# A transformer block on one core: down weights prepared in the FFN, first loads whole, head outputs ahead of half of the projections

### Which function is being tuned?

```python
# x: 2 x 1024 x 256, 16 heads of 128, FFN width 704 with quantised weights, all float32
mod = (_silu(L0_c) @ L0_wmod).reshape(2, 6, 1, -1)
sa, ca, ga, sb, cb, gb = (mod[:, i] for i in range(6))
# ga and gb are kept at least 0.25 away from zero
h = _layernorm(x) * (1 + ca) + sa
q, k, v = split_heads(h @ w_qkv)                    # 16 heads
probs = softmax(q @ k.T / sqrt(128))
x = x + ga * (merge_heads(probs @ v) @ w_o)
h = _layernorm(x) * (1 + cb) + sb
W = (wq - 128.0) * scale[:, None]                   # for gate, up and down
x = x + gb * ((silu(h @ W_gate.T) * (h @ W_up.T)) @ W_down.T)
```

### What does the change do?

The three banks of down weights are transposed, copied and split in the first FFN block, behind gate and up of its parts 0, 1 and 3, instead of in the last pair; the first down product waits for the splits. In the set-up the q and k weights of both heads are loaded whole, behind the second block of x, instead of the first head's ahead of it and the second's behind it. The first pair's first outputs are no longer written by ScalarE straight into `attn`; GpSimd clears these tiles in step 15 and adds both heads, one add more for each of eight tiles. The gate columns are made in step 3 instead of 5. In all pairs the head outputs come ahead of the projection in the steps that hold the first half of a projection block.

```diff
-        FFN_AT = dict(enumerate((6, 7, 16, 22, 24, 30, 8, 14, 16)))
-        ZERO_AT = {24: (QT - 1, 13, 4), 31: (13, 16, 6)}
+        FFN_AT = dict(enumerate((6, 7, 16, 22, 24, 30)))
+        ZERO_AT = {15: (0, 9, 2), 24: (9, 13, 4), 31: (13, 16, 6)}
+        DOWN_AT = {0: FFN_GU, 1: FFN_GU + 1, 3: FFN_GU + 2}
-        GCOL_AT, GSP_AT, GATE_AT = 5, 7, (10, 11)
+        GCOL_AT, GSP_AT, GATE_AT = 3, 7, (10, 11)
...
@@ sync: first loads
-            for w in range(2):
-                load_wqk(0, w, wqk0_in)
             load_x(1)
             for w in range(2):
-                load_wqk(1, w, wqkv_in)
+                load_first(w, wqkv_in)
             load_x(2)
             load_x(3)
-            sp.dma_start(wraw[:, 2, :, :], qkv_v[2, :, :, 0:2 * DH]).then_inc(wv_in, 16)
+            load_first(2, wv_in)
...
@@ gpsimd: y_add
-                if i == 0 and not (isinstance(n, int) and n < QT):
-                    pool.wait_ge(attn_zero, len(ZERO_AT))
+                if i == 0:
+                    pool.wait_ge(attn_zero, 1 if isinstance(n, int) and n < QT else len(ZERO_AT))
...
-                if isinstance(n, int) and n < QT:
-
-                    nc.gpsimd.tensor_tensor(attn[:, t, :], attn[:, t, :], scaled[:, D:2 * D], ALU.add)\
-                      .then_inc(y_added, 2)
-                    return
...
@@ scalar: split_wqk
-                if isinstance(p, int) and p == a == 0:
-                    act.wait_ge(wqk0_in, 32)
-                else:
-                    act.wait_ge(wqkv_in, p * 48 + 32)
+                act.wait_ge(wqkv_in, p * 48 + 32)
...
@@ scalar: y_scale
-                begins = isinstance(n, int) and n < QT
-                if begins and i == 0:
-
-                    act.wait_ge(hT_lo, NB * DC)
-                    act.wait_ge(ffnw_mm, FFN_Y)
...
-                    to = attn[:, b * QT + i, :] if begins and a == 0 else out[:, a * D:(a + 1) * D]
...
@@ scalar: the FFN
+                    if nb == 0 and k in DOWN_AT:
+                        ffn_weights_hi(DOWN_AT[k])
...
@@ tensor: pair
                     run_scores(t, j % 2, t % 2)
...
+                    if half:
+                        project()
                     phase, ms = y_matmuls(t, last)
...
                             run_y(y_count(p, phase), m // YM, m % YM, 1 - phase)
+                    if half == 0:
+                        project()
...
@@ tensor: gate_up and run_down
                     last.then_inc(gu_mm, 1)
+                    if nb == 0 and k in DOWN_AT:
+                        run_ffn_transposes(DOWN_AT[k])
...
                     pe.wait_ge(y_direct, QT - YP)
+                    pe.wait_ge(ffnw_split, len(ffn_banks))
...
@@ vector: the FFN
                     if nb == 0:
+                        if k in DOWN_AT:
+                            ffn_split(DOWN_AT[k])
                         if k == 0:
```

More of the change, by code:

```diff
@@ L222, in adaln_block @@
         wmod0_in, wmod1_in, wmodg_in = [sem(f"wmod0_in{n}") for n in range(2)], sem("wmod1_in"), sem("wmodg_in")
-        wqk0_in, wqkv_in, wv_in, wo_in = sem("wqk0_in"), sem("wqkv_in"), sem("wv_in"), sem("wo_in")
+        wqkv_in, wv_in, wo_in = sem("wqkv_in"), sem("wv_in"), sem("wo_in")
         stored = sem("stored")
@@ L290, in adaln_block, with ffn_of @@
         FFN_Y = DC
-        FFN_AT = dict(enumerate((6, 7, 16, 22, 24, 30, 8, 14, 16)))
-        ZERO_AT = {24: (QT - 1, 13, 4), 31: (13, 16, 6)}
[L294 to L298, removed]
-        GCOL_AT, GSP_AT, GATE_AT = 5, 7, (10, 11)
-        assert len(ffn_banks) == len(FFN_AT) and DC == 2
+        FFN_AT = dict(enumerate((6, 7, 16, 22, 24, 30)))
+        ZERO_AT = {15: (0, 9, 2), 24: (9, 13, 4), 31: (13, 16, 6)}
+        DOWN_AT = {0: FFN_GU, 1: FFN_GU + 1, 3: FFN_GU + 2}
+        def ffn_of(t, first):
+            return next((k for k, at in FFN_AT.items() if at == t and first), None)
+        GCOL_AT, GSP_AT, GATE_AT = 3, 7, (10, 11)
+        assert len(ffn_banks) == len(FFN_AT) + len(DOWN_AT) and DC == 2
         XNT_AT = {0: (2, (0, 1)), 1: (3, (0,)), 2: (3, (1,))}
@@ L327, in gu_bank, with through_misc @@
             return four[2 * ((n + 1) % 2) + half]
-        def through_misc(t, first, last):
+        def through_misc(t, first):
             if not first and t < QT:
                 return FFN_GU
-            ks = range(FFN_Y, FFN_GU) if first else range(FFN_GU, len(FFN_AT)) if last else ()
+            ks = range(FFN_Y, FFN_GU) if first else ()
             return max((k + 1 for k in ks if FFN_AT[k] < t), default=0)
@@ L369, in load_x, with load_first @@
                 sp.dma_start(x[:, t:t + TB, :], x_v[t // QT, :, t % QT:t % QT + TB, :]).then_inc(x_in[n], 16)
-            def load_wqk(a, w, signal):
-                head = slice(a * DH, (a + 1) * DH)
-                sp.dma_start(wraw[:, w, :, head], qkv_v[w, :, :, head]).then_inc(signal, 16)
+            def load_first(w, signal):
+                sp.dma_start(wraw[:, w, :, :], qkv_v[w, :, :, 0:2 * DH]).then_inc(signal, 16)
             wmod_v = wmod_d.rearrange("(c p) n -> p c n", p=P)
@@ L695, in y_scale @@
                 out = ysc[:, ysc_at(i), :] if out is None else out
-                begins = isinstance(n, int) and n < QT
-                if begins and i == 0:
-                    act.wait_ge(hT_lo, NB * DC)
-                    act.wait_ge(ffnw_mm, FFN_Y)
                 for a in range(2):
-                    to = attn[:, b * QT + i, :] if begins and a == 0 else out[:, a * D:(a + 1) * D]
-                    last = nc.scalar.activation(to, bank[:, a * D:(a + 1) * D], ACT.Copy,
+                    last = nc.scalar.activation(out[:, a * D:(a + 1) * D],
+                                                bank[:, a * D:(a + 1) * D], ACT.Copy,
                                                 scale=colsum[:, 2 * b + a, i:i + 1])
@@ L724, in wvT_hi, with ffn_weights_hi @@
                 nc.scalar.activation(wvTh[:, :, :, :], misc[:, :], ACT.Copy).then_inc(wvo_hi, 1)
+            def ffn_weights_hi(k):
+                rows, cols, hi, _ = ffn_views(ffn_banks[k])
+                act.wait_ge(ffnw_mm, k + 1)
+                nc.scalar.activation(hi, ffn_psum(k)[0:rows, 0:cols], ACT.Copy).then_inc(ffnw_hi, 1)
             def tile_sums(t):
@@ L756, in pair @@
                         hT_block(0, *HT_AT[t])
-                    k = ffn_of(t - 1, first, last)
+                    k = ffn_of(t - 1, first)
                     if k is not None:
-                        rows, cols, hi, _ = ffn_views(ffn_banks[k])
-                        act.wait_ge(ffnw_mm, k + 1)
-                        nc.scalar.activation(hi, ffn_psum(k)[0:rows, 0:cols], ACT.Copy).then_inc(ffnw_hi, 1)
+                        ffn_weights_hi(k)
                     if last or t not in (BEHIND - 1, BEHIND):
@@ L1035, in run_mvo, with run_ffn_transposes @@
                 last.then_inc(wvo_mm, 1)
-            def run_ffn_transposes(k, p):
+            def run_ffn_transposes(k):
                 kind = ffn_banks[k][0]
@@ L1044, in run_ffn_transposes @@
                 else:
-                    pe.wait_ge(sums_done, sums_count(p, (FFN_AT[k] - CSTEP - 1) // QT - 1, 1))
-                    if FFN_AT[k] < QT + CSTEP:
-                        pe.wait_ge(wvo_lo, p * WVO + 1)
+                    if k < FFN_GU:
+                        pe.wait_ge(sums_done, sums_count(0, (FFN_AT[k] - CSTEP - 1) // QT - 1, 1))
+                    else:
+                        pe.wait_ge(sums_done, sums_count(PAIRS, -1, 0))
                     if k > FFN_Y:
@@ L1070, in pair @@
                     if qt == CSTEP and not (first and j == 0):
-                        run_sums(p, j - 1, 0, through_misc(t, first, last))
+                        run_sums(p, j - 1, 0, through_misc(t, first))
                     if qt == 0:
@@ L1087, in pair, with project @@
                     run_scores(t, j % 2, t % 2)
-                    if not (first and t == 0) and not (last and ahead >= UNITS):
+                    def project():
+                        if (first and t == 0) or (last and ahead >= UNITS):
+                            return
                         if ahead >= UNITS and at == half == 0:
@@ L1119, in pair @@
                               (proj_read, PAIRS * 4 * UNITS))
-                    k = ffn_of(t, first, last)
+                    k = ffn_of(t, first)
                     if k is not None:
-                        run_ffn_transposes(k, p)
+                        run_ffn_transposes(k)
                     if qt == CSTEP + 1 and not (first and j == 0):
```

### What did one profiled run look like?

How to read it: one execution, slowest core, us unless ns; L and a number is a source line. 1 busy time by engine, 2 the same in 40 slices (tenths; PEclk the granted TensorE clock), 3 DMA queues, 4 the chain that set the end, 5 groups by cost and what they waited for, 6 DMA issues and landing times.

```text
span 882.5 us, 14063 instructions
## 1 busy us (share of the span) xinstructions
PE 866.1 (98%) x4154; PEld 720.2 (82%) x4154; DVE 758.0 (86%) x999; ACT 692.7 (78%) x1676; POOL 549.8 (62%) x477
## 2 busy tenths in 40 slices
PE   5999999999999999999999999999999999999998
PEld 4878888888888888888888888888888887778887
DVE  6899888999889988998899889998899889986645
ACT  3768988888888888888888888888888897854442
POOL 3955646776576757676749566765766573764222
PEclk9999999999999999999999999999999999999999
DMA  8110001000100000000100010001000000000001
GB/s 269 47 49 1 1 0 37 13 1 2 36 12 0 1 24 24 0 0 1 48 0 0 1 48 0 0 1 36 12 0 0 0 2 0 1 1 7 25 19 48
DMA packets 17848, 16.99 MB, mean 19 GB/s; under 512 B 3584, under 2 KB 16768, under 8 KB 17792
## 3 DMA queue, kind: packets, MB, share of 16 engines
q1 hardware_dynamic: 17792, 16.40, 6.0%
HBM read 14.30 MB, written 2.10 MB: 19 GB/s over the span
## 4 chain that ended last, share of the span: by engine, by line
PE 89%; DVE 5%; issue 3%; ACT 1%; DMA 1%; SPq 0%; DVEq 0%; ACTq 0%
PE score L967 36%; PE proj L937 18%; PE ybank L982 18%; DVE psumw L1312 3%; PE misc L1004 3%; PE score L863 2%; PE score L864 2%; PE score L865 2%; PE ybank L864 1%; PE ybank L865 1%; PE ybank L863 1%; DMA x<-in_L_attn_x 1%; PE score L918 1%; DVE nmax L1301 1%; ACT prob L790 0%
## 5 line engine op out<-in xcount | busy, mean ns | idle before, releaser
L967 PE MATMUL score<-qk 128*128 128x512 f32 x1536 | 401.7, 397 | 1.5 <-ACT prob L790 1.3
L1301 DVE TENSOR_REDUCE nmax<-score 128x1 f32<-128x1024 f32 x256 | 311.3, 1216 | 74.8 <-PE score L967 71.9
L967 PEld LDWEIGHTS score<-qk 128*128 128x128 f32 x1536 | 281.2, 189 | 59.8 <-ACT prob L790 4.5
L457 POOL TENSOR_TENSOR qk<-praw,qk 128x512 fp32r<-128x512 f32 x124 | 200.5, 1618 | 195.2 <-ACT qk L666 194.8
L790 ACT ACTIVATE prob<-score,nmax 128x1024 f32<-128x1024 f32 x256 | 284.0, 1109 | 48.3 <-DVE nmax L1301 47.5
L1312 DVE SCALAR_TENSOR_TENSOR psumw<-prob,rz,psumw 128x1024 f32<-128x1024 f32 x224 | 318.1, 1420 | 0.1
L475 POOL TENSOR_TENSOR attn<-attn,ysc 128x256 f32<-128x256 f32 x226 | 217.0, 963 | 52.9 <-ACT ysc L703 44.0
L663 ACT ACTIVATE praw<-proj 128x512 f32<-128x512 f32 x126 | 75.4, 598 | 66.0 <-PE proj L937 65.1
L937 PE MATMUL proj<-hTh,wqkh 128*128 128x512 f32 x252 | 99.5, 395 | 3.2 <-DVE hTl L1255 3.2
L937 PE MATMUL proj<-hTh,wqkl 128*128 128x512 f32 x252 | 98.9, 392 | 0.0
L937 PE MATMUL proj<-hTl,wqkh 128*128 128x512 f32 x252 | 98.8, 392 | 0.0
(11 more groups left out here) (193 smaller groups left out, 1044.5 us busy)
## 6 DMA issues: line engine op xcount, KB each, us to landing
wraw<-in_L_attn_w_qkv SPq DMA_DIRECT2D x22, 256.0 KB, 3.0
x<-in_L_attn_x SPq DMA_DIRECT2D x4, 512.0 KB, 7.5
woraw<-in_L_attn_w_o SPq DMA_DIRECT2D x8, 256.0 KB, 2.7
out<-attn SPq DMA_DIRECT2D x16, 128.0 KB, 1.9
wdraw<-in_L_ffn_wq_down SPq DMA_DIRECT2D x1, 704.0 KB, 4.3
attn<-in_L_ffn_wq_gate SPq DMA_DIRECT2D x1, 640.0 KB, 8.7
attn<-in_L_ffn_wq_up SPq DMA_DIRECT2D x1, 640.0 KB, 4.7
prob<-in_L_wmod SPq DMA_DIRECT2D x2, 256.0 KB, 4.2
```

The lines of the kernel that those rows point to most:

```text
L457: nc.gpsimd.tensor_tensor(qk[:, par, 2 * w + 1, cols], praw[:, at % 2, :], f32(qk[:, par, 2 * w, cols]), ALU.subtract).then_inc(proj_lo, 1)
L967: last = nc.tensor.matmul(score[buf][:, h, :], st[:, tile], mov[:, h * BANK:(h + 1) * BANK], start=n == 0, stop=n == 2)
L1301: nc.vector.tensor_reduce(nmax[:, t % 4:t % 4 + 1], score[t % 2][:, :, :], AX.XY, ALU.max, negate=True).then_inc(max_done, 1)
```

### How long did it take before?

| what | value |
|---|---|
| median of three runs | 880.58 us (880.38 to 883.41) |
| profiled execution's own time / its span | 884.28 us / 882.5 us |
| TensorE busy | 866.1 us (98%) |
| VectorE busy | 758.0 us (86%) |
| ScalarE busy | 692.7 us (78%) |
| GpSimd busy | 549.8 us (62%) |
| mean granted TensorE clock | 0.998 |

### What was expected?

The prediction took TensorE to bound nearly the whole run, with VectorE leading in the last head pair. Its terms summed as 880.6 - 0.9 (down weights) - 0.4 (start) = 879.3 us, range 877.0 to 882.5 us.

### Faster or slower?

About level: a run takes 0.28% more time than it did.

| what | before | after |
|---|---|---|
| median of 20 runs | 880.53 us (879.78 to 883.41) | 883.76 us (882.39 to 885.25) |
| ratio to the time before, 95% interval | | 1.0028 (1.0022 to 1.0034) |
| profiled execution's own time / its span | 884.28 / 882.5 us | 883.29 / 881.5 us |
| TensorE / VectorE busy | 866.1 / 758.0 us | 865.4 / 744.7 us |
| ScalarE / GpSimd busy | 692.7 / 549.8 us | 692.5 / 553.8 us |

A forecast was written before the change was run, and what follows sets the result against it.

The forecast's parts named there:

- TensorE bounds nearly the whole run: Whole kernel: TensorE sets the time outside set-up, except the last head pair from about 727 us, where VectorE leads.
- The down weights: Last pair loses 0.88 + 1.34 = 2.2 us of transposes and splits; first FFN block gains 1.3 us; net about -0.9 us.
- The start: Set-up: second block of x, a 7.19 us DMA before TensorE's first projection, is issued ahead of the weights; -0.4 us.
- GpSimd's extra adds: First pair: eight more adds and an earlier memset fit GpSimd's slack, 15.87 of 30.00 us busy between 60 and 90 us.
- Output matmuls ahead of the projection: Head outputs before the projection's first half only reorder back-to-back TensorE work, with no bank wait listed outside set-up; counted 0.
- The strongest way to the other side: Output matmuls 0.68 us earlier meet unread banks or unfinished weight splits, once in seven pairs: 4.8 us, giving about 885 us.
- the likeliest of the three bands: Whole kernel: within 0.5% at chance 0.78, against 0.12 for faster and 0.10 for slower by over 0.5%.

### Why was the prediction wrong?

The forecast was 879.3 us, between 877.0 and 882.5 us, a little faster; 883.76 us was measured, 0.28% (0.22 to 0.34) slower. The step that failed is the one that put the new order of outputs and projection at nothing; it cost about 4 us. The main cause is the new order on TensorE: with head outputs ahead of the first half of a projection, the output matmul of step 21 reaches its PSUM bank before ScalarE has read it. That stall is 0.53 us in each of seven pairs. The order alone, put on the kernel before, made it 0.46% (0.29 to 0.62) slower, about 4.1 us; with it undone in the changed kernel the time was 0.9979 (0.9967 to 0.9991) of that before, and with it undone in step 21 alone 0.9983 (0.9972 to 0.9994).

**TensorE bounds nearly the whole run, the last pair from 727 us on is VectorE's.** Right for the middle pairs and the last. It leaves out the opening of the first pair, if that is not counted as set-up: between 33.0 and 54.8 us, in its steps 3 to 9, VectorE was busy 21.20 of 21.77 us and TensorE 20.36 us, and there the change gained more than was forecast (below). That TensorE is full is also why the stall counts in full: 0.53 us lost in step 21 lengthens the step from 3.51 to 4.06 us, and no later step takes it back.

**The down weights: 2.2 us off the last pair, 1.3 us onto the FFN, net -0.9 us.** Right, and by the paths that were named. With this move alone, the last pair lost 0.48 us in steps 8 and 9 and 0.45 us in step 14 (the two groups of transposes, 0.44 us each) and 1.41 us in steps 16 to 20 (VectorE's splits, forecast at 1.34 us), 2.35 us in all, and what follows the pair grew by 1.39 us. The time was 0.9988 (0.9975 to 1.0002) of the kernel before.

**The start, -0.4 us from loading x ahead of the weights.** Not shown as a gain. The move did what it was meant to: VectorE began the statistics of the second block of x at 8.90 to 9.24 us in the five traces with the new loads, without a wait, against 9.85, 10.46 and 11.43 us in the three with the old ones, where it waited for that load. But TensorE's first projection began at 13.43 to 13.93 us with the new loads and at 13.43, 13.95 and 14.91 us with the old, and the first scores at 24.29 to 24.78 us and at 24.29, 24.81 and 25.81 us. The trace that the forecast was read from is the late one of the three: its load of x took 7.19 us on the chain, and 5.61 us in the trace with the same loads and only the order changed. That spread covers a gain of 0.4 us.

The set-up part as a whole gained more than forecast: alone it gave a ratio of 0.9976 (0.9963 to 0.9989), and the piece of it that the traces show clearly is 1.31 us in steps 3 to 9 of the first pair (21.78 to 20.47 us). There the gate columns moved from step 5 to step 3: step 3 grew by 1.5 us, and steps 5, 6, 8 and 9 shrank by 1.1, 0.4, 0.8 and 0.6 us. VectorE's accumulations from about step 3 to 7 came to 8.50 us instead of 10.16 us. Whether the shorter accumulations carry the gain or the new place itself does was not tried apart. The rest of the gain is open: among runs with a mean clock of 0.999 or more the set-up alone took 878.6 us against 879.6 us, among those below it 880.5 us against 882.5 us.

**GpSimd's extra adds are free.** Right: with the set-up alone, steps 11 to 31 of the first pair took 60.91 us against 60.92 us. The row given for it, 60 to 90 us, ends before the adds of the kernel before begin (90.97 us); where they run, GpSimd was busy 21.93 of 40.00 us (80 to 120 us) before, and 28.08 of 40.00 us (78 to 118 us) with the set-up alone, so the room was there.

**Output matmuls ahead of the projection: "I count 0".** This is the step that failed. It argued from the list of waits: no wait for a projection or output bank was listed outside the set-up, so a reordering of back-to-back work would be free. But a list of waits shows waits that happened; it says nothing of how near the next one is. The distance stood in the timeline of the kernel before: in step 21 ScalarE finished reading the bank at 370.04 us and TensorE wrote to it at 370.36 us. In the six middle pairs this margin was 0.32 to 0.36 us, and it cannot carry a move of 0.68 us. With 0.32 us the difference is 0.36 us; the matmul then starts 0.05 us after the read has ended, and the next one follows it after 0.34 us instead of 0.23 us, which makes up the 0.53 us.

Step 21 is where this came. In the second half of a pair it is the first step in which TensorE takes up a third output block, which needs the bank of the first. ScalarE comes to the first block's read late by its own program order: in step 20 it waits for the projection and reads it (0.60 + 0.63 us), and only then reads the output bank (0.82 us). With the two swapped in ScalarE's program and TensorE's new order kept, the stall was gone (step 21 at 3.53 us) and the kernel took 0.9985 (0.9973 to 0.9998) of the time before. Step 9 has the same wait in small, 0.15 us, in six pairs. ScalarE's read and the first matmul into the bank that it frees, in the kernel before and then in the changed one:

```profile
335.49 0.83 ACT L703 ACTIVATE ysc<-ybank,colsum 128x256 f32<-128x256 f32 x2
337.03 0.39 PE L982 MATMUL ybank<-mvoh,hTh 128*128 128x512 f32 x1
```

```profile
333.22 0.83 ACT L686 ACTIVATE ysc<-ybank,colsum 128x256 f32<-128x256 f32 x2
334.11 0.50 PE L972 MATMUL ybank<-mvoh,hTh 128*128 128x512 f32 x1
```

Here the margin before was 337.03 - 336.32 = 0.71 us, a little more than the move of 0.68 us, and the step still became 0.15 us longer; 0.10 us of it is that the next matmul follows after 0.33 us instead of 0.23 us. A margin just as large as the move was not enough.

The Trainium skill's page "PSUM — Partial Sum Buffer", section "Engine vs sequencer instructions", says that ScalarE's queue is strictly first in, first out, and that matmuls start in program order. The traces agree on both sides: three projection matmuls, whose bank ScalarE had read by 366.52 us, stood behind the stalled output matmul until 369.45 us, and ScalarE's read of the output bank stood behind its reads of the projection.

**The strongest way to the other side**, output matmuls that meet banks not yet read by ScalarE or weight splits not yet finished by VectorE, named this mechanism, once in each of seven pairs, at 7 x 0.68 = 4.8 us. Step 21 gives 7 x 0.53 = 3.7 us and step 9 gives 6 x 0.15 = 0.9 us, 4.6 us together; of its two causes, ScalarE's reads were the right one and VectorE's weight splits played no part. Its total of about 885 us left out the gains of the other parts; with the -0.9 and -0.4 us of the forecast it is 880.6 - 1.3 + 4.8 = 884.1 us, close to the 883.76 us measured. The 0.28% measured lies above the stated range and yet inside the likeliest of the three bands, within 0.5%. The mechanism itself stood only as the way to a time over 0.5% slower, at a chance of 0.10, though a look at the margin in one step of the trace before would have shown it coming.

Summed from the traces: first pair -1.3 us, down weights -1.0 us, order +4.6 us, or +2.3 us, against 2.5 us by the ratio and 3.2 us between the medians. The two profiled executions differ the other way, by -1.0 us, through pieces that vary from one execution to the next: the start (-1.0 us), the clock in step 10 of the first pair (-1.4 us) and step 20 of the middle pairs (-1.1 us). The parts timed alone (set-up, down weights, order) sum to -0.24 - 0.12 + 0.46 = +0.10%, but each has an interval of more than 0.1% to either side, so this sum agrees only within its uncertainty and is the weaker evidence.

### What carries over to other kernels?

On an engine that is full, a reordering is not free because no wait is listed: for each bank that is used earlier, subtract the end of its last read from its next use in the timeline, in every step with a place of its own in the schedule, and compare that margin with the move; a margin that is only just larger is not safe (0.71 us against 0.68 us still cost 0.15 us here). When such a margin is too small, look at the order of the engine that frees the bank before giving the move up; here two reads swapped on ScalarE, in one step of 32, took most of the cost away (from a ratio of 1.0028 to 0.9985). And when a change has three parts, a small loss can hide two gains: undo them one at a time.

### What did the hardware show that was not expected?

**The granted clock of TensorE fell in some executions and not in others.** It fell between about 52 and 60 us in five of the eight traces of this study, in all three with the old set-up and in two of the five with the new one, from 2.4 GHz to half of it, 1.2 GHz, for a few microseconds. Here are two traces with the same set-up, first the changed kernel with the order undone, where the clock held, then the one with ScalarE's reads swapped, where it fell. The columns are the stretch and its length in us, the busy time and number of instructions of PE, PEld, DVE, ACT and POOL, the granted clock as a share of 2.4 GHz, the DMA share and GB/s:

```profile
50.00:53.00 3.00, 2.77 (x21) 2.59 (x21) 3.00 (x5) 1.33 (x3) 3.00 (x4) 1.00 0.04 12
53.00:56.00 3.00, 3.00 (x21) 2.59 (x20) 2.97 (x6) 2.42 (x4) 1.31 (x2) 1.00 0.18 54
```

```profile
50.00:53.00 3.00, 2.75 (x21) 2.52 (x21) 3.00 (x5) 1.39 (x3) 3.00 (x4) 1.00 0.08 22
53.00:56.00 3.00, 3.00 (x11) 2.47 (x10) 2.97 (x6) 1.66 (x3) 1.16 (x1) 0.53 0.15 27
```

What TensorE did from 50 to 53 us looks alike in both, busy 2.77 and 2.75 us of 3.00 us. Step 10 of the first pair took 3.55 us without the fall, and 4.97 to 5.01 us with it (6.28 us where only the order was changed). The 20 runs of the changed kernel fall into two groups by their mean clock: eight at 0.999 or 1.0 with a median of 882.7 us, twelve at 0.998 or below with 884.1 us. Of the kernel before, as timed beside the experiments, the same two groups are 880.7 and 883.2 us, and 879.6 and 882.5 us. So 1.4 to 2.9 us, about as much as this change's effect, come and go with the same kernel, and one profiled execution of each kernel could not have judged the change.

**VectorE's accumulation has no fixed length.** The same 128x1024 operation took 1.28 us in the median of the kernel before and up to 2.39 us beside GpSimd. Near 45 us in the kernel before, VectorE's accumulation, and the GpSimd work that it overlapped, the second of two 128x512 subtractions and a small gate operation:

```profile
45.17 2.36 DVE L1312 SCALAR_TENSOR_TENSOR psumw<-prob,rz,psumw 128x1024 f32<-128x1024 f32 x1
```

```profile
42.93 3.52 POOL L457 TENSOR_TENSOR qk<-praw,qk 128x512 fp32r<-128x512 f32 x2
46.42 1.22 POOL L514 TENSOR_SCALAR gsign<-gcol 128x8 f32<-128x8 f32 x1
```

With the set-up alone changed, the same accumulation met GpSimd's small gate operations alone and took 1.28 us:

```profile
43.92 1.28 DVE L1296 SCALAR_TENSOR_TENSOR psumw<-prob,rz,psumw 128x1024 f32<-128x1024 f32 x1
```

```profile
41.68 2.27 POOL L454 TENSOR_TENSOR qk<-praw,qk 128x512 fp32r<-128x512 f32 x1
43.94 0.26 POOL L506 TENSOR_SCALAR gsign<-gcol 128x8 f32<-128x8 f32 x1
```

The Trainium skill's page "SBUF — State Buffer", section "Who interferes with whom", says that a VectorE instruction with two SBUF inputs contends with a GpSimd instruction that reads SBUF. These rows agree with it; no run here changed GpSimd's work alone to show that it is the cause.
